# Batch softmax of a soft mixture of experts: its once-per-chunk vector work placed in single iterations, ahead of the first eviction of expert rows

## The chip, the cores and the metric

The kernel runs on one core of one Trainium2 chip. The metric is the device time of one execution in microseconds, and the smaller the better. The engines are named as in the profile: PE (TensorE, matmuls), PEld (its weight loads), DVE (VectorE), ACT (ScalarE), POOL (GpSimd) and SP (SyncE, which issues all DMAs).

## The reference, cut to what matters

A decoder layer over 64 sequences of 128 tokens and 256 features: windowed self-attention, differential cross-attention, and a soft mixture of 64 experts with 32 slots each, every part with a residual and a layer norm. The change touches the last part only:

```
logits   = einsum('bmd,dnp->bmnp', x, phi)              # 64 x 128 x (64*32)
dispatch = softmax(logits, axis=0)                      # over the batch
combine  = softmax(logits.reshape(b, m, n*p), axis=-1)  # over the 2048 slots
slots    = einsum('bmd,bmnp->bnpd', x, dispatch)
y        = einsum('bnpd,nde->bnpe', slots, W) + b
out      = einsum('bnpd,bmnp->bmd', y, combine)
```

The dispatch softmax needs, for each token and slot, a maximum and a sum over all 64 sequences. The combine softmax is made with a running row maximum over the slots.

## The kernel before

The first half (to about 2130 us) does the two attentions and leaves the normed activations in DRAM as fp16 pairs (high and low part). It is the same in both kernels. The second half is the expert stage. Its slots are cut into NCH = 16 chunks of 128 slots (4 experts), and the sequences into NQ = 16 groups of four, called quads. One iteration `t` of the software pipeline works on one quad in every stage, each at its own lag: logits of quad `t`, exponentials of the group sums at `E_LAG` = 5, dispatch weights at `D_LAG` = 22, slot sums at `S_LAG` = 23, expert products (y) and the transposed combine weights at 24, output product and accumulation at `O_LAG` = 25. There are 256 quads of chunks, so a chunk is 16 iterations; "iteration 5 of a chunk" below is a `t` with t mod 16 = 5.

Each engine has its own hand-written loop over `t`; an engine runs its instructions strictly in the order of that loop, and waits at semaphores in it. The order on PE in an iteration is: first half of the y products (L669 for the bias, L672), first half of the slot sums (L685), output product (L724, four products side by side), second half of y, second half of the slot sums, logits (L699), transposes of combine weights (L711). `expert_pair(y, half)` waits for `f_y_lo`, since both halves of y use one PSUM bank, and DVE's `y_lo` (L1271) is what frees it; before it ACT's `y_hi` (L906) reads the same bank. The slot sums work likewise with ACT's L912 and DVE's `slots_lo` (L1288). The first half of y also waits for the second `slots_lo` of the iteration before. The output product waits for L1299 (the low part of the transposed combine weights) and for the accumulation of the quad before.

DVE in an iteration: running maximum over the quads (L1208 or L1211), row maxima (L1213), L1299, `y_lo` and `slots_lo` for half 0, four accumulations (L1283), then `y_lo` and `slots_lo` for half 1. The work that comes once per four quads or once per chunk stands between them:

- the group maximum (L1219) every fourth iteration (0, 4, 8, 12 of a chunk), ahead of L1299
- `group_sums` (L1256) every fourth iteration (1, 5, 9, 13), after the accumulations
- `chunk_maxima` in iteration 0: L1226 new row maximum, L1232 maximum over the four groups, L1236 its negative, L1241 difference, L1243 copy, L1247 differences for the factors
- with the last `group_sums` of a chunk, in iteration 5: L1260 scaled sums, L1262 their sum, L1266 reciprocal
- `phi_lo` (L1199) in iteration 6, behind ACT's `phi_hi` (L881) of the same iteration

ACT takes the exponential of the factors (L947) in iteration 0, ahead of its copy of the logits (L961). POOL in an iteration: shift for dispatch (L1430), shift for the sums (L1443), product with the reciprocal (L1447), sum of the group (L1451, three iterations of four), low part of dispatch (L1454), and in four iterations of a chunk the low part of an expert's weights (L1418). SP loads the quads of x, the experts' weights and phi ahead of these.

## Time and profile before

| | us |
|---|---|
| median of three runs | 4509.82 (4499.0 to 4510.85) |
| profiled execution, its own time | 4497.06 |
| its span | 4495.3 |
| expert stage, first and last copy of logits (L961) | 2131.41 and 4221.71 |
| PE busy over the span | 3845.6 (86%) |
| DVE busy | 3472.9 (77%) |
| ACT busy | 3463.3 (77%) |
| POOL busy | 2525.9 (56%) |

Busy time is the time in which an instruction of that engine ran. The profile is of one execution, somewhat faster than the median of the other three. A matmul's record overlaps its neighbours', so a busy PE is one that was never without a matmul in flight.

### The profile page before, as it was taken

How to read it: one execution, taken by the hardware profiler on the slowest of the kernel's cores; microseconds unless marked ns; L12 is line 12 of the kernel's file. 1: busy time of each engine (PE TensorE's matmuls, PEld its weight loads, DVE VectorE, ACT ScalarE, POOL GpSimd, SP SyncE). 2: the span in 40 equal slices, each digit the busy share in tenths (PEclk: the TensorE clock that was granted, in tenths of full speed). 3: DMA queues.
4: the chain of work that ended last, by engine and by line, in shares of the span. 5: the costliest groups of instructions: out<-in, count | busy, mean ns of one | idle time of the engine just before them, and what ended most of it. 6: DMA issues, size and time to landing. Idle time of an engine off the chain costs nothing.

```text
span 4495.3 us, 152428 instructions
## 1 busy us (share of the span) xinstructions
PE 3845.6 (86%) x50434; PEld 3108.0 (69%) x50434; DVE 3472.9 (77%) x10770; ACT 3463.3 (77%) x11325; POOL 2525.9 (56%) x2126
## 2 busy tenths in 40 slices
PE   4888888888888888875699999999999999999882
PEld 3666666666666666653588888888888888888771
DVE  4877777777777777775578888888888888788766
ACT  4988888888888888885477777777777777777764
POOL 1444444444444444444677677677766777777741
PEclk9999999999999999997899999999999999999996
DMA  1222222222222222222444444344444444444324
GB/s 53 71 75 67 75 69 70 74 65 75 64 75 67 73 68 74 72 66 81 150 127 140 129 136 132 124 140 133 134 124 131 130 142 134 129 130 128 104 67 159
DMA packets 544476, 455.99 MB, mean 101 GB/s; under 512 B 45504, under 2 KB 535744, under 8 KB 544064
## 3 DMA queue, kind: packets, MB, share of 16 engines
q1 hardware_dynamic: 544064, 450.28, 32.6%
q8 instruction: 285, 4.67, 0.4%
q14 instruction: 127, 1.04, 0.1%
HBM read 391.38 MB, written 33.55 MB: 95 GB/s over the span
## 4 chain that ended last, share of the span: by engine, by line
PE 41%; ACT 18%; issue 16%; DVE 15%; POOL 6%; ACTq 2%; DVEq 1%; SPq 1%; DMA 1%; POOLq 0%
PE bank_score_b L672 10%; ACT arena L774 7%; PE bank_score_a L685 5%; PE bank_score_s L724 5%; PE bank_turn L699 4%; ACT arena L783 4%; PE bank_value L573 3%; PE bank_score_b L669 2%; PE bank_turn L484 2%; PE bank_score_s L517 2%; PE bank_turn L493 2%; PE bank_score_a L534 2%; DVE arena L1271 2%; ACT arena L792 2%; POOL arena L1454 1%
## 5 line engine op out<-in xcount | busy, mean ns | idle before, releaser
L672 PE MATMUL bank_score_b<-arena 128*128 128x256 f16 x6144 | 831.4, 277 | 0.0
L774 ACT ACTIVATE arena<-arena 128x128 f32<-128x128 f32 x2048 | 799.0, 410 | 1.3 <-DVE arena L1033 1.1
L1381 POOL TENSOR_TENSOR arena<-arena 128x512 f32<-128x512 f32 x256 | 266.1, 1040 | 803.0 <-DVE arena L1067 803.0
L672 PEld LDWEIGHTS bank_score_b<-arena 128*128 128x128 f16 x6144 | 609.7, 99 | 73.3
L1271 DVE TENSOR_TENSOR arena<-bank_score_b,arena 128x512 f16<-128x512 f32 x512 | 351.7, 687 | 249.8 <-ACT arena L906 244.0
L906 ACT ACTIVATE arena<-bank_score_b 128x512 f16<-128x512 f32 x512 | 303.5, 593 | 307.0 <-PE bank_score_b L672 307.0
L1009 DVE TENSOR_TENSOR arena<-bank_turn,arena 128x256 f16<-128x256 f32 (+3 forms) x704 | 331.2, 492 | 217.4 <-ACT arena L762 216.9
L762 ACT ACTIVATE arena<-bank_turn 128x256 f16<-128x256 f32 (+3 forms) x704 | 303.3, 443 | 218.6 <-PE bank_turn L484 123.2
L685 PE MATMUL bank_score_a<-arena 128*128 128x128 f16 x6144 | 440.3, 223 | 3.3 <-DVE arena L1288 1.8
L724 PE MATMUL bank_score_s<-arena 32*128 32x257 f16 x3072 | 387.5, 271 | 53.4 <-DVE arena L1299 53.4
L699 PE MATMUL bank_turn<-arena 128*128 128x128 f16 x6144 | 395.1, 222 | 43.2 <-DVE arena L1211 27.3
L1447 POOL TENSOR_TENSOR arena<-arena 128x512 f32<-128x512 f32 x256 | 324.8, 1269 | 188.0 <-ACT arena L925 168.5
L774 ACT ACTIVATION_READ_ACCUMULATOR arena<-arena (+1 forms) x2048 | 428.0, 209 | 0.0
L685 PEld LDWEIGHTS bank_score_a<-arena 128*128 128x128 f16 x6144 | 399.0, 100 | 17.8 <-DVE arena L1288 2.1
L1370 POOL TENSOR_TENSOR arena<-arena 128x1 f32<-128x1 f32 (+1 forms) x192 | 257.0, 1339 | 266.8 <-DVE arena L1089 266.7
L669 PE MATMUL bank_score_b<-arena 128*128 128x256 f16 x1024 | 285.9, 279 | 129.0 <-DVE arena L1288 117.9
L699 PEld LDWEIGHTS bank_turn<-arena 128*128 128x128 f16 x6144 | 362.7, 99 | 47.5 <-issue 27.5
L783 ACT ACTIVATE arena<-bank_score_s,arena 128x128 f32<-128x128 f32 x1024 | 361.8, 374 | 37.2 <-DVE arena L1027 37.2
L724 PE MATMUL bank_prob_s<-arena 32*128 32x257 f16 x3072 | 387.5, 271 | 0.0
L724 PE MATMUL bank_prob_c<-arena 32*128 32x257 f16 x3072 | 387.5, 271 | 0.0
L724 PE MATMUL bank_value<-arena 32*128 32x257 f16 x3072 | 387.4, 271 | 0.0
L1454 POOL TENSOR_TENSOR arena<-arena 128x512 f16<-128x512 f32 x256 | 297.1, 1161 | 127.2 <-ACT arena L938 127.2
(139 smaller groups left out, 11849.3 us busy)
## 6 DMA issues: line engine op xcount, KB each, us to landing
arena<-scratch_x2T SPq DMA_DIRECT2D x256, 512.0 KB, 4.7
arena<-scratch_x_parts SPq DMA_DIRECT2D x256, 512.0 KB, 3.9
arena<-in_mask_dram SPq DMA_DIRECT2D x256, 256.0 KB, 2.9
arena<-arena SPq DMA_DIRECT2D x1536, 16.0 KB, 1.8
arena<-in_x_dram SPq DMA_DIRECT2D x128, 128.0 KB, 2.7
arena<-in_w_ffn_dram SPq DMA_DIRECT2D x64, 256.0 KB, 4.2
arena<-in_ctx_dram SPq DMA_DIRECT2D x64, 128.0 KB, 2.6
scratch_x<-arena SPq DMA_DIRECT2D x64, 128.0 KB, 1.8
```

The lines of the kernel that those rows point to most:

```text
L669: mm(dst, f_pick[:, n:n + 1].broadcast_to([P, P]), f_bias_rows, start=True, stop=False)
L672: last = mm(dst, f_slT[:, y % 2, a, k, x_].rearrange("p b s -> p (b s)"), f_w[:, slot, p, k, x_, :], start=False, stop=k == DT - 1 and i == 2)
L685: last = mm(b_slots[:, j * P:(j + 1) * P], f_x[:, s % 2, j, a, e * P:(e + 1) * P], f_dp[:, s % 2, p, j, :], start=i == 0, stop=i == 2)
L699: last = mm(b_logits[:, j * P:(j + 1) * P], f_xt[:, l % 2, j, a, k, :], f_phi[:, l // NQ % 2, p, k, :], start=k + i == 0, stop=k == DT - 1 ...
L724: last = mm(b_out[b][:, 0:DA], f_cT[rows, o % 2, a, x_, :], f_y[rows, o % 2, p, x_, 0:DA], start=x_ + i == 0, stop=x_ == EC - 1 and i == 2)
L774: last = nc.scalar.activation(c_prob[:, r, :], c_prob[:, r, :], ACT.Exp, bias=c_negmax[:, r:r + 1], scale=-1.0, accum_out=one(c_sum[:, st. ...
L783: last = nc.scalar.activation(s_prob[:, h, :], bank["score_s"][:, j * S:(j + 1) * S], ACT.Exp, bias=s_negmax[:, h:h + 1], accum_out=one(s_ ...
L906: nc.scalar.activation(f_y[:, y % 2, HI, 2 * half:2 * half + 2, 0:D], in3(b_y[:, :], 2), COPY).then_inc(sig["f_y_hi"], 1)
L1009: nc.vector.tensor_tensor(dst, in3(src[:, 0:tiles * P], tiles), hi, ALU.subtract).then_inc(sig["turn_read"], 1)
L1271: nc.vector.tensor_tensor(f_y[:, y % 2, LO, part, 0:D], in3(b_y[:, :], 2), f_y[:, y % 2, HI, part, 0:D], ALU.subtract).then_inc(sig["f_y_l ...
L1447: pool.tensor_tensor(f_d, f_d, over_quad(f_rsum[:, d // NQ % 2]), ALU.mult).then_inc(sig["f_dispatch"], 1)
L1454: pool.tensor_tensor(f_dp[:, d % 2, LO], f_d, f_dp[:, d % 2, HI], ALU.subtract).then_inc(sig["f_dispatch_lo"], 1)
```

## The change

The once-per-chunk and once-per-group work of DVE is taken out of its places and put into one function, `between`, which stands behind L1299 and ahead of `y_lo(y, 0)`. In the same step

- the chunk's maxima go from iteration 0 to iteration 2 (`MAX_AT` = 18), their factor differences to iteration 3, ACT's exponential of the factors to iteration 4, the scaled sums to iteration 6, their sum and reciprocal to iteration 7
- `phi_lo` stands one iteration behind ACT's `phi_hi`, which itself goes from iteration 6 to 10 (`PHI_AT`), and the expert weights from iterations 9, 12, 15, 2 to 10, 13, 0, 3 (`W_FIRST`)
- the dispatch lag and all behind it grow by two iterations, `RINGQ` by two quads, and `f_chunkmax` is held twice, so that the next chunk's row maxima don't overwrite it

The arithmetic is the same.

```diff
@@ -259,7 +259,7 @@
         used[0] = 0
         DA = D + 1
         DY = D + 4
-        RINGQ = 25
+        RINGQ = 27
         acc = carve([B, DA])
         ffn_start = used[0]
         logits = carve([RINGQ, Q4, P])
@@ -288,12 +288,13 @@
         f_factor = carve([GROUPS, P])
         f_max, f_rsum = carve([2, P]), carve([2, P])
         f_sum = carve([P])
-        f_chunkmax, f_rowmax, f_newmax, f_rowdiff = (carve([B]) for _ in range(4))
+        f_rowmax, f_newmax, f_rowdiff = (carve([B]) for _ in range(3))
+        f_chunkmax = carve([2, B])
         f_neg, f_keep = carve([2, B]), carve([2, B])
         n_half = carve([16])
         NALL = NCH * NQ
 
-        E_LAG, D_LAG = GQ + 1, NQ + 6
+        E_LAG, D_LAG = GQ + 1, NQ + 8
         S_LAG, Y_LAG, C_LAG, O_LAG = D_LAG + 1, D_LAG + 2, D_LAG + 2, D_LAG + 3
         T_END = NALL + O_LAG
         assert C_LAG < RINGQ
@@ -303,7 +304,8 @@
             q = t - lag
             return q if 0 <= q < NALL else None
 
-        W_FIRST, W_EVERY, PHI_AT = 9, 3, 6
+        W_FIRST, W_EVERY, PHI_AT = 10, 3, 10
+        MAX_AT, DIFF_AT, FACTOR_AT, SCALE_AT, SUM_AT = (NQ + n for n in (2, 3, 4, 6, 7))
 
         def expert_at(t):
 
@@ -314,6 +316,10 @@
 
             c = (t - PHI_AT) // NQ + 1
             return c if (t - PHI_AT) % NQ == 0 and 0 < c < NCH else None
+
+        def chunk_at(t, offset):
+
+            return (t - offset) // NQ if t >= offset and (t - offset) % NQ == 0 and (t - offset) // NQ < NCH else None
 
         def one(ap):
             return ap.rearrange("p o n -> p (o n)")
@@ -942,12 +948,13 @@
                     y_hi(y, 1)
                 if s is not None:
                     slots_hi(s, 1)
-                if t % NQ == 0 and 0 < t <= NALL:
-                    act.wait_ge(sig["f_diff"], t // NQ)
+                n = chunk_at(t, FACTOR_AT)
+                if n is not None:
+                    act.wait_ge(sig["f_diff"], n + 1)
                     nc.scalar.activation(flat(f_factor), flat(f_factor), EXP).then_inc(sig["f_factor"], 1)
-                    if t > NQ:
-                        act.wait_ge(sig["f_rowdiff"], t // NQ - 1)
-                        nc.scalar.activation(f_keep[:, (t // NQ - 1) % 2], f_rowdiff, EXP).then_inc(sig["f_keep"], 1)
+                    if n:
+                        act.wait_ge(sig["f_rowdiff"], n)
+                        nc.scalar.activation(f_keep[:, n % 2], f_rowdiff, EXP).then_inc(sig["f_keep"], 1)
                 n, c = expert_at(t), phi_at(t)
                 if n is not None:
                     expert_hi(n)
@@ -1210,22 +1217,24 @@
                     dve.wait_ge(sig["f_max4"], l)
                     nc.vector.tensor_tensor(f_max4.rearrange("p q n -> p (q n)"), f_max4.rearrange("p q n -> p (q n)"), b_logits[:, :],
                                             ALU.max).then_inc(sig["f_max4"], 1)
-                nc.vector.reduce_max(f_chunkmax[:, k * Q4:(k + 1) * Q4], logits[:, l % RINGQ], AX.X).then_inc(sig["f_chunkmax"], 1)
-                if k % GQ == GQ - 1:
-                    j = k // GQ
-                    dve.wait_ge(sig["f_max4"], l + 1)
-                    if c:
-                        dve.wait_ge(sig["f_e_shifted"], (c - 1) * NQ + (j + 1) * GQ)
-                    nc.vector.reduce_max(f_group_max[:, j], f_max4.rearrange("p q n -> p n q"), AX.X).then_inc(sig["f_group_max"], 1)
+                nc.vector.reduce_max(f_chunkmax[:, c % 2, k * Q4:(k + 1) * Q4], logits[:, l % RINGQ], AX.X).then_inc(sig["f_chunkmax"], 1)
+
+            def group_max(l):
+
+                c, j = l // NQ, l % NQ // GQ
+                dve.wait_ge(sig["f_max4"], l + 1)
+                if c:
+                    dve.wait_ge(sig["f_e_shifted"], (c - 1) * NQ + (j + 1) * GQ)
+                nc.vector.reduce_max(f_group_max[:, j], f_max4.rearrange("p q n -> p n q"), AX.X).then_inc(sig["f_group_max"], 1)
 
             def chunk_maxima(c):
 
                 dve.wait_ge(sig["f_chunkmax"], (c + 1) * NQ)
                 if c:
                     dve.wait_ge(sig["f_rowmax"], c)
-                    nc.vector.tensor_tensor(f_newmax, f_rowmax, f_chunkmax, ALU.max).then_inc(sig["f_newmax"], 1)
+                    nc.vector.tensor_tensor(f_newmax, f_rowmax, f_chunkmax[:, c % 2], ALU.max).then_inc(sig["f_newmax"], 1)
                 else:
-                    nc.vector.tensor_copy(f_newmax, f_chunkmax).then_inc(sig["f_newmax"], 1)
+                    nc.vector.tensor_copy(f_newmax, f_chunkmax[:, c % 2]).then_inc(sig["f_newmax"], 1)
                 dve.wait_ge(sig["f_group_max"], (c + 1) * GROUPS)
                 if c >= 2:
                     dve.wait_ge(sig["f_d_shifted"], (c - 1) * NQ)
@@ -1241,6 +1250,9 @@
                     nc.vector.tensor_tensor(f_rowdiff, f_rowmax, f_newmax, ALU.subtract).then_inc(sig["f_rowdiff"], 1)
                     dve.wait_ge(sig["f_rowdiff"], c)
                 nc.vector.tensor_copy(f_rowmax, f_newmax).then_inc(sig["f_rowmax"], 1)
+
+            def factor_differences(c):
+
                 dve.wait_ge(sig["f_max"], c + 1)
                 if c:
                     dve.wait_ge(sig["f_scaled"], c)
@@ -1254,16 +1266,39 @@
                 if c and j == 0:
                     dve.wait_ge(sig["f_scaled"], c)
                 nc.vector.reduce_sum(f_group_sum[:, j], f_sum4[:, e // GQ % 2].rearrange("p q n -> p n q"), AX.X).then_inc(sig["f_group_sum"], 1)
-                if j == GROUPS - 1:
-                    dve.wait_ge(sig["f_group_sum"], (c + 1) * GROUPS)
-                    dve.wait_ge(sig["f_factor"], c + 1)
-                    nc.vector.tensor_tensor(f_factor, f_factor, f_group_sum, ALU.mult).then_inc(sig["f_scaled"], 1)
-                    dve.wait_ge(sig["f_scaled"], c + 1)
-                    nc.vector.reduce_sum(f_sum, f_factor.rearrange("p j n -> p n j"), AX.X).then_inc(sig["f_sum"], 1)
-                    dve.wait_ge(sig["f_sum"], c + 1)
-                    if c >= 2:
-                        dve.wait_ge(sig["f_dispatch"], (c - 1) * NQ)
-                    nc.vector.reciprocal(f_rsum[:, c % 2], f_sum).then_inc(sig["f_rsum"], 1)
+
+            def scaled_sums(c):
+
+                dve.wait_ge(sig["f_group_sum"], (c + 1) * GROUPS)
+                dve.wait_ge(sig["f_factor"], c + 1)
+                if c:
+                    dve.wait_ge(sig["f_sum"], c)
+                nc.vector.tensor_tensor(f_factor, f_factor, f_group_sum, ALU.mult).then_inc(sig["f_scaled"], 1)
+
+            def chunk_sum(c):
+
+                dve.wait_ge(sig["f_scaled"], c + 1)
+                if c:
+                    dve.wait_ge(sig["f_rsum"], c)
+                nc.vector.reduce_sum(f_sum, f_factor.rearrange("p j n -> p n j"), AX.X).then_inc(sig["f_sum"], 1)
+                dve.wait_ge(sig["f_sum"], c + 1)
+                if c >= 2:
+                    dve.wait_ge(sig["f_dispatch"], (c - 1) * NQ)
+                nc.vector.reciprocal(f_rsum[:, c % 2], f_sum).then_inc(sig["f_rsum"], 1)
+
+            def between(t, l, e):
+
+                if l is not None and l % GQ == GQ - 1:
+                    group_max(l)
+                if e is not None and e % GQ == GQ - 1:
+                    group_sums(e)
+                for offset, part in ((MAX_AT, chunk_maxima), (DIFF_AT, factor_differences), (SCALE_AT, scaled_sums), (SUM_AT, chunk_sum)):
+                    c = chunk_at(t, offset)
+                    if c is not None:
+                        part(c)
+                n = phi_at(t - 1)
+                if n is not None:
+                    phi_lo(n)
 
             def y_lo(y, half):
                 dve.wait_ge(sig["f_y_hi"], 2 * y + half + 1)
@@ -1290,7 +1325,7 @@
                                         f_slT[:, s % 2, HI, h].rearrange("p x b n -> p b x n"), ALU.subtract).then_inc(sig["f_slots_lo"], 1)
 
             phi_lo(0)
-            for t in range(T_END + 1):
+            for t in range(T_END):
                 l, e, s, y, turned, o = (quad_at(t, lag) for lag in (1, E_LAG + 1, S_LAG, Y_LAG, C_LAG + 1, O_LAG))
                 if l is not None:
                     maxima(l)
@@ -1298,6 +1333,7 @@
                     dve.wait_ge(sig["f_cT_hi"], turned + 1)
                     nc.vector.tensor_tensor(f_cT[:, turned % 2, LO].rearrange("p q m -> p (q m)"), b_cT[:, :],
                                             f_cT[:, turned % 2, HI].rearrange("p q m -> p (q m)"), ALU.subtract).then_inc(sig["f_cT_lo"], 1)
+                between(t, l, e)
                 if y is not None:
                     y_lo(y, 0)
                 if s is not None:
@@ -1305,13 +1341,6 @@
                 if o is not None:
                     for j in range(Q4):
                         accumulate(o, j)
-                if l is not None and l % NQ == NQ - 1:
-                    chunk_maxima(l // NQ)
-                if e is not None and e % GQ == GQ - 1:
-                    group_sums(e)
-                n = phi_at(t)
-                if n is not None:
-                    phi_lo(n)
                 if y is not None:
                     y_lo(y, 1)
                 if s is not None:
```

DVE's order at a chunk edge, before, from the row maxima of iteration 0 of a chunk (`...` leaves out the rest of the first half, up to the accumulations):

```order
L1213 TENSOR_REDUCE arena<-arena 128x4
L1219 TENSOR_REDUCE arena<-arena 128x128
L1299 TENSOR_TENSOR arena<-bank_turn,arena 128x512
...
L1226 TENSOR_TENSOR arena<-arena 128x64
L1232 TENSOR_REDUCE arena<-arena 128x128
L1236 TENSOR_SCALAR arena<-arena 128x64
L1241 TENSOR_TENSOR arena<-arena 128x64
L1243 COPY arena<-arena 128x64
L1247 TENSOR_TENSOR arena<-arena 128x512
L1271 TENSOR_TENSOR arena<-bank_score_b,arena 128x2x256
L1288 TENSOR_TENSOR arena<-bank_score_a,arena 128x4x4x32
```

DVE's order in the changed kernel, iteration 2 of a chunk and the start of iteration 3 (L1334 was L1299, L1306 was L1271, L1323 was L1288; L1235 to L1252 were L1226 to L1243, L1259 was L1247):

```order
L1220 TENSOR_REDUCE arena<-arena 128x4
L1334 TENSOR_TENSOR arena<-bank_turn,arena 128x512
L1235 TENSOR_TENSOR arena<-arena 128x64
L1241 TENSOR_REDUCE arena<-arena 128x128
L1245 TENSOR_SCALAR arena<-arena 128x64
L1250 TENSOR_TENSOR arena<-arena 128x64
L1252 COPY arena<-arena 128x64
L1306 TENSOR_TENSOR arena<-bank_score_b,arena 128x2x256
L1323 TENSOR_TENSOR arena<-bank_score_a,arena 128x4x4x32
...
L1334 TENSOR_TENSOR arena<-bank_turn,arena 128x512
L1259 TENSOR_TENSOR arena<-arena 128x512
L1306 TENSOR_TENSOR arena<-bank_score_b,arena 128x2x256
L1323 TENSOR_TENSOR arena<-bank_score_a,arena 128x4x4x32
```

The group maximum no longer stands ahead of L1299, the maxima stand ahead of the first `y_lo` and not the second, and the factor differences have gone to the next iteration.

DVE's order where the sums of a chunk end, before (from the last accumulations of iteration 5):

```order
L1283 SCALAR_TENSOR_TENSOR arena<-arena,bank_prob_s 128x257
L1283 SCALAR_TENSOR_TENSOR arena<-arena,bank_value 128x257
L1256 TENSOR_REDUCE arena<-arena 128x128
L1260 TENSOR_TENSOR arena<-arena 128x512
L1262 TENSOR_REDUCE arena<-arena 128x128
L1266 RECIPROCAL arena<-arena 128x128
L1271 TENSOR_TENSOR arena<-bank_score_b,arena 128x2x256
L1288 TENSOR_TENSOR arena<-bank_score_a,arena 128x4x4x32
```

and in the changed kernel the scaled sums in iteration 6 (L1276 was L1260):

```order
L1220 TENSOR_REDUCE arena<-arena 128x4
L1334 TENSOR_TENSOR arena<-bank_turn,arena 128x512
L1276 TENSOR_TENSOR arena<-arena 128x512
L1306 TENSOR_TENSOR arena<-bank_score_b,arena 128x2x256
L1323 TENSOR_TENSOR arena<-bank_score_a,arena 128x4x4x32
```

The four instructions that stood in one row ahead of the second `y_lo` stand in iterations 5, 6 and 7 of the changed kernel, each time ahead of the first.

## Rows read from the trace of the kernel before

A row of a timeline is start, duration, engine, line, operation, output and input with their shapes, count, and in brackets how long the engine was idle before it and what ended that. A row of windows is the stretch, its length, the busy time (and instructions) of PE, PEld, DVE, ACT and POOL, TensorE's granted clock as a share of full speed, and the DMA share and GB/s.

**Rows 1.** Windows: most of the expert stage, and one ordinary iteration of it.

```profile
2226.00:4222.00 1996.00, 1846.40 (x29621) 1635.49 (x29620) 1621.08 (x2798) 1466.91 (x3111) 1421.87 (x1158) 0.98 0.42 132
...
2719.58:2727.33 7.75, 7.75 (x130) 6.93 (x129) 6.47 (x12) 6.71 (x14) 4.28 (x5) 1.00 0.47 138
```

**Rows 2.** Waits of PE in 2226:4222: total us, times, longest.

```profile
PE bank_score_b L669 <- DVE arena L1288: 89.1, 41, 2.8
PE bank_score_s L724 <- DVE arena L1299: 50.9, 57, 0.9
PE bank_score_b L669 <- DVE arena L1271: 8.3, 44, 0.2
```

**Rows 3.** Timeline, ACT: logits copies of iterations 24 and 255 (start, us).

```profile
2229.34 0.60 ACT L961 ACTIVATE arena<-bank_turn 128x512 f32<-128x512 f32 x1 [0.74 <-PE bank_turn L699]
...
4221.71 0.60 ACT L961 ACTIVATE arena<-bank_turn 128x512 f32<-128x512 f32 x1 [0.23 <-PE bank_turn L699]
```

**Rows 4.** Timeline: DVE, POOL and PE in an ordinary iteration (iteration 2, chunk 5).

```profile
2721.41 0.68 DVE L1299 TENSOR_TENSOR arena<-bank_turn,arena 128x512 f16<-128x512 f32 x1
2722.21 0.69 DVE L1271 TENSOR_TENSOR arena<-bank_score_b,arena 128x512 f16<-128x512 f32 x1
...
2721.26 1.27 POOL L1447 TENSOR_TENSOR arena<-arena 128x512 f32<-128x512 f32 x1 [1.21 <-ACT arena L925]
2723.45 1.28 POOL L1451 TENSOR_TENSOR arena<-arena 128x512 f32<-128x512 f32 x1 [0.92 <-ACT arena L933]
2724.67 1.17 POOL L1454 TENSOR_TENSOR arena<-arena 128x512 f16<-128x512 f32 x1
...
2723.58 0.28 PE L669 MATMUL bank_score_b<-arena 128*128 128x256 f16 x1
```

**Rows 5.** Timeline: the first `y_lo` and second half of y after an expert's weights.

```profile
2730.76 0.69 DVE L1271 TENSOR_TENSOR arena<-bank_score_b,arena 128x512 f16<-128x512 f32 x1 [0.92 <-ACT arena L906]
...
2731.60 0.27 PE L669 MATMUL bank_score_b<-arena 128*128 128x256 f16 x1 [0.20 <-DVE arena L1271]
```

**Rows 6.** Timeline, chunk edge (iteration 0): DVE, POOL, then PE.

```profile
2707.07 0.45 DVE L1226 TENSOR_TENSOR arena<-arena 128x64 f32<-128x64 f32 x1
2707.45 1.04 DVE L1232 TENSOR_REDUCE arena<-arena 128x128 f32<-128x512 f32 x1
2708.42 0.51 DVE L1236 TENSOR_SCALAR arena<-arena 128x64 f32<-128x64 f32 x1
...
2709.09 1.14 DVE L1243 COPY arena<-arena 128x64 f32<-128x64 f32 x1
2710.16 0.68 DVE L1247 TENSOR_TENSOR arena<-arena 128x512 f32<-128x512 f32 x1
...
2706.28 1.16 POOL L1454 TENSOR_TENSOR arena<-arena 128x512 f16<-128x512 f32 x1
...
2708.84 1.35 POOL L1443 TENSOR_TENSOR arena<-arena 128x512 f32<-128x512 f32 x1
...
2712.09 0.28 PE L669 MATMUL bank_score_b<-arena 128*128 128x256 f16 x1 [2.56 <-DVE arena L1288]
```

**Rows 7.** Timeline: end of a chunk's sums (iteration 5), DVE, then PE.

```profile
2751.58 1.06 DVE L1262 TENSOR_REDUCE arena<-arena 128x128 f32<-128x512 f32 x1
...
2753.55 0.63 DVE L1271 TENSOR_TENSOR arena<-bank_score_b,arena 128x512 f16<-128x512 f32 x1
...
2754.83 0.28 PE L669 MATMUL bank_score_b<-arena 128*128 128x256 f16 x1 [2.61 <-DVE arena L1288]
```

**Rows 8.** Windows: just behind the pauses of rows 7 and 6.

```profile
2755.05:2758.46 3.41, 3.41 (x22) 2.65 (x20) 1.51 (x3) 0.60 (x1) 0.00 (x0) 0.50 0.15 53
2711.80:2715.20 3.40, 3.11 (x58) 2.79 (x62) 2.85 (x6) 2.63 (x6) 1.26 (x1) 1.00 0.32 107
```

**Rows 9.** Timeline, ACT: two copies of logits in the filling pipeline.

```profile
2204.32 0.60 ACT L961 ACTIVATE arena<-bank_turn 128x512 f32<-128x512 f32 x1
...
2207.37 0.58 ACT L961 ACTIVATE arena<-bank_turn 128x512 f32<-128x512 f32 x1
```

## The prediction

> **What bounds the kernel now.** I read the windows first. Over most of the expert stage PE is busy 1846.4 of 1996.0 us, and in an ordinary iteration 7.75 of 7.75 [rows 1]: PE sets the pace, and DVE has 7.75 - 6.47 = 1.28 us to spare. So only what makes PE stand still, or slows its clock, can be won. The copies of the logits of iterations 24 and 255 are 4221.71 - 2229.34 = 1992.4 us apart [rows 3]. That is 231 iterations, and at 7.75 they would take 1790.3. The excess is 202 us, 14.0 per chunk of 16 iterations.
>
> The waits of PE say where most of it is: 89.1 us for the second `slots_lo` ahead of the first half of y, 50.9 us for L1299 ahead of the output product (57 times, that is 0.9 each, where the group maximum stands ahead of L1299), and 8.3 us for `y_lo` ahead of the second half of y [rows 2]. They make 148. The timelines show the pieces of the 89.1: at a chunk edge PE stands 2.56 us behind the maxima [rows 6], and where the sums end 2.61 us [rows 7]. Behind the second of these the granted clock is 0.50 for 3.41 us, that is 1.2 and not 2.4 GHz, with PE busy all the time; behind the first it is 1.00 in chunk 5 [rows 8]. At half speed 3.41 us hold 1.7 us of work, so such a stretch costs 1.7. The mean clock of the stage, 0.98 [rows 1], makes 0.02 x 1996 / 0.5 = 80 us at half speed, or 23 such stretches, 1.6 per chunk: one at the sums and one at about every other edge. At 1.7 each they are 40 of the 202 - 148 = 54 us left.
>
> **What is removed.** The group maximum no longer holds L1299 (50.9 us). The maxima, differences, scaled sums and reciprocal no longer hold the second `slots_lo` (89.1). The two chains in which DVE, ACT and DVE again waited within one iteration (factors in iteration 0, phi in iteration 6) are cut, since each part now has an iteration to itself.
>
> **What the new place costs.** All of it is now put between L1299 and the first `y_lo`. In an ordinary iteration L1299 starts at 2721.41 and takes 0.68, and the next instruction starts some 0.08 before the end of one (L1232 0.07 before that of L1226 [rows 6]), so 0.60 behind: `y_lo` could start at 2722.01. It starts at 2722.21, held by ACT [rows 4]. The second half of y starts at 2723.58. Where an expert's weights hold ACT, `y_lo` starts at 2730.76 and the second half of y at 2731.60, 0.84 later, having waited 0.20 [rows 5]. So `y_lo` must start by 2723.58 - 0.84 = 2722.74 to hold nobody: a piece that takes X on DVE costs PE X - (2722.74 - 2722.01) = X - 0.73. Behind it, the accumulations and second `y_lo` have the same delay and DVE's idle time of the iteration to make it up, so I count no second pause; what is queued behind the pieces are both evictions and the accumulations, and PE's second half of y waits for the first of them.
>
> - *Group maxima and group sums.* A reduction of 512 columns takes 2708.42 - 2707.45 = 0.97 to the next start [rows 6]: 0.25 each, eight per chunk, 2.0. (In iterations 1 and 4 this coincides with ACT's own delay by an expert and covers it.)
> - *Differences and scaled sums.* L1247 takes 0.68 [rows 6], so 0.60 each by themselves, so nothing. But both read two SBUF operands, and rows show such instructions waiting for POOL: at the chunk edge L1226 works on 64 columns and ends at 2707.52, just behind POOL's L1454 (2706.28 + 1.16 = 2707.44); L1243, another 64 columns, takes 1.14 and ends at 2710.23, behind POOL's L1443 (2708.84 + 1.35 = 2710.19) [rows 6]. At the new place POOL is in L1447 until 2721.26 + 1.27 = 2722.53 [rows 4], 0.52 into the piece. X is 0.52 + 0.60 = 1.12: 0.39 each, 0.8 for the two.
> - *Sum and reciprocal.* From 2751.58 to the `y_lo` at 2753.55, 1.97 [rows 7]: 1.24.
> - *Maxima.* At the edge L1226 to L1247 took 2710.16 - 2707.07 = 3.09 [rows 6]. At the new place the first waits for L1447 (0.52), the reduction follows (0.97), and the negative would start at 2722.01 + 0.52 + 0.01 + 0.97 = 2723.51. POOL starts L1451 at 2723.45 and runs back to back with L1454 until 2725.84 [rows 4]. The negative then waits for L1451, and the copy for L1454, as at the edge for two POOL instructions in a row. The next start is about 2725.88, so X = 3.87 and the pause 3.14. If the negative gets in ahead of L1451, a gap of 0.06, only the copy waits, until 2724.8, and the pause is 2.0. I take the longer, by the starts as they are.
> - *Clock.* A pause of 2.61 brought half clock in each chunk, and one of 2.56 in about half of them, by the 1.6 per chunk above [rows 6, 7]. For 3.14 in three of four I add 0.75 x 1.7 = 1.25; for 2.0 it would be 0.5; for 1.24 and less nothing.
> - *Experts and phi.* ACT's delay by an expert costs 0.2 to 0.25 in one later iteration [rows 5] as before; with `phi_lo`, which also has two SBUF operands and lands in such an iteration, 1.0 in all beside the two covered above.
>
> The sum is 2.0 + 0.8 + 1.24 + 3.14 + 1.25 + 1.0 = 9.4 per chunk against 14.0.
>
> The Trainium skill (SBUF — State Buffer, "Who interferes with whom") states that VectorE's second port pair is shared with GpSimd under an exclusive lock: copies, `tensor_scalar` and any instruction with two SBUF inputs block until the other is done, while `tensor_reduce` never does. The trace agrees, with the 0.45 and 1.14 us for 64 columns above. By mere durations instead (0.38 + 0.97 + 0.2 for each of the three small ones) the maxima would be 2.0 long and pause PE 1.2 us; by the rule 3.1.
>
> **Longer lags.** Two more iterations fill the pipeline, at 2207.37 - 2204.32 = 3.05 each [rows 9]. Two more drain it, and two fewer run in full; a draining one lacks the logits but I price it at a full 7.75, so the rest cancels: +6.1. Against it, the edges that fall in filling and draining gain too: a chunk's 4.6 or more, and in the fill the chains of DVE and ACT are cut. I take +6.1 - 6.1 = 0, from -3 to +6.
>
> **The sum.** 229 iterations are 14.3 chunks: 9.4 x 14.3 = 135 against 202, a gain of 67 us. The profiled execution took 4497.1, so it would take 4430. The three timed runs stand higher, at a median of 4509.8; the mean of all four is 4504, from which it would take 4437. I put the forecast between the two, at 4434. The other cases are reckoned from 4504.
>
> **The rivals.**
>
> 1. *The negative gets in ahead of L1451.* The same, with a pause of 2.0 and less half clock: 9.4 - 1.14 - 0.75 = 7.5 per chunk, 107 in all, a gain of 95: 4504 - 95 = 4409. For it speaks that the margin is 0.06 us, and that the pauses ahead of it may shift POOL against DVE by more than that; against it that by the rows POOL is first.
> 2. *Nearly all is hidden.* If POOL holds nobody and the clock stays up, the maxima cost 1.2, the differences nothing: 5.5 per chunk, a gain of 123: 4381. Against it stands L1243's 1.14 for 64 columns [rows 6].
> 3. *There is no slack at the new place (slower).* If ahead of `y_lo` every piece costs its whole length, as when the accumulations and second `y_lo` can't make up what the first lost, each of the 13 pieces of a chunk costs 0.73 more, 9.5 per chunk: 9.4 + 9.5 = 18.9, 270 us against 202, 4504 + 68 = 4572. It decides from the point where half of the 0.73 is gone (67 / (13 x 14.3) = 0.36). Against it: `y_lo` started 0.80 later in rows 5 than by DVE alone and PE waited 0.20 only, and DVE has 1.28 to spare.
> 4. *No change.* Slack of about 0.4 instead of 0.73, or half clock behind several of the small pauses too (each 1.7; 4.6 / 1.7, three more per chunk would eat the gain). Against it: 57 pauses of 0.9 for L1299 [rows 2] left the mean clock of the stage at 0.98 [rows 1].
>
> **How the numbers follow.** The forecast, with a pause of about 3 us for the maxima: 0.55, its own range 4415 to 4460. Rival 1: 0.25. Rival 2: 0.10. Rival 3: 0.04. Rival 4, 4495 to 4515: 0.06. The range runs from 4390, which takes in rival 1 with its 15 us for an uncertain tail and slack, to 4460, which takes in a fall of the clock in every chunk and 0.1 us more on each piece. A difference under 0.3% (13.5 us) can't be told from none here: faster by more 0.92, within 0.04, slower by more 0.04.
>
> **What would show it.** In the profile after, L1334 (was L1299) should release PE's output product without a wait (50.9 us gone), and the wait for the second `slots_lo` (89.1) should fall to a few us. In their place PE should wait for `y_lo` (L1306) ahead of the second half of y: 0.2 or so eight times per chunk, 1.2 once, 3.1 once, together some 90 us in the 14 chunks. The copy L1252 or the negative L1245 should take over 1 us. Half clock should stand once per chunk, behind the maxima. The prediction is wrong if PE's waits for other releasers grow, if the ordinary iteration is no longer 7.75, or if the pause behind the maxima is not 2 to 3.2 us.

## The result and the profile after

The changed kernel takes 4383.4 us (median of four, 4382.2 to 4387.2) against 4509.2 before: the ratio is 0.9727, with an interval of 0.9710 to 0.9744. It is 126 us faster, 7 us below the forecast's range. The sign and what bounds the kernel were right. The size was not: 67 us were forecast, above all because one wait of DVE for POOL did not come.

The profiled executions differ by 114.9 us of span. Cores view, before, after, and a second trace of the kernel before (span, mean granted clock):

```profile
core 0: 4495.3 us, clock 0.942
```
```profile
core 0: 4380.4 us, clock 0.950
```
```profile
core 0: 4507.5 us, clock 0.939
```

The expert stage again, cut at its copies of logits (L968 after): iterations 0, 26 and 255. Filling lasts until every part of the pipeline has work (iteration 24 before, 26 after); from there to iteration 255 the iterations are full; the rest is draining.

```profile
2132.97 0.60 ACT L968 ACTIVATE arena<-bank_turn 128x512 f32<-128x512 f32 x1 [4.48 <-PE bank_turn L705]
...
2230.90 0.60 ACT L968 ACTIVATE arena<-bank_turn 128x512 f32<-128x512 f32 x1
...
4101.01 0.60 ACT L968 ACTIVATE arena<-bank_turn 128x512 f32<-128x512 f32 x1 [0.74 <-PE bank_turn L705]
```

| us | before | after |
|---|---|---|
| start to iteration 0 | 2131.4 | 2133.0 |
| filling: to iteration 24, 26 | 97.9 | 97.9 |
| full: 231, 229 iterations | 1992.4 | 1870.1 |
| excess: what the full iterations take over 7.75 each | 202 | 95 |
| draining: from 255 to the end | 273.6 | 279.4 |

So 107 us come out of the excess of [rows 3], two full iterations less are 15.5, and draining gives 5.8 back. Windows view of the 229 full iterations after (the same columns as the first of [rows 1]):

```profile
2230.90:4101.01 1870.11, 1798.17 (x29314) 1604.91 (x29313) 1598.73 (x2774) 1445.64 (x3077) 1404.76 (x1148) 1.00 0.44 140
```

The waits of PE in 2226:4222, against [rows 2]: the 50.9 us for the low part of the combine weights are gone, and so are the 89.1 for the second `slots_lo` (L1323 after). The 14.9 us that this view still shows for it are 15 waits behind 4101, in the draining, which this window takes in after and not before. In their place stands the first `y_lo` (L1306): 67.7 us in 147 waits, 65.9 in 143 of them in the full iterations.

```profile
PE bank_score_b L675 <- DVE arena L1306: 67.7, 147, 2.0
...
PE bank_score_b L675 <- DVE arena L1323: 14.9, 15, 1.1
```

The maxima in iteration 2 of chunk 6, timeline of DVE, POOL, then PE. They answer to [rows 4] and [rows 6]:

```profile
2811.96 0.68 DVE L1334 TENSOR_TENSOR arena<-bank_turn,arena 128x512 f16<-128x512 f32 x1
2812.55 0.61 DVE L1235 TENSOR_TENSOR arena<-arena 128x64 f32<-128x64 f32 x1
2813.08 1.04 DVE L1241 TENSOR_REDUCE arena<-arena 128x128 f32<-128x512 f32 x1
2814.05 0.17 DVE L1245 TENSOR_SCALAR arena<-arena 128x64 f32<-128x64 f32 x1
2814.15 0.20 DVE L1250 TENSOR_TENSOR arena<-arena 128x64 f32<-128x64 f32 x1
2814.39 1.15 DVE L1252 COPY arena<-arena 128x64 f32<-128x64 f32 x1
2815.46 0.68 DVE L1306 TENSOR_TENSOR arena<-bank_score_b,arena 128x512 f16<-128x512 f32 x1
...
2811.81 1.27 POOL L1476 TENSOR_TENSOR arena<-arena 128x512 f32<-128x512 f32 x1 [0.41 <-ACT arena L931]
2814.12 1.36 POOL L1480 TENSOR_TENSOR arena<-arena 128x512 f32<-128x512 f32 x1 [1.04 <-ACT arena L939]
2815.45 1.15 POOL L1483 TENSOR_TENSOR arena<-arena 128x512 f16<-128x512 f32 x1
...
2816.28 0.27 PE L675 MATMUL bank_score_b<-arena 128*128 128x256 f16 x1 [1.95 <-DVE arena L1306]
```

L1235 waits for POOL's L1476 as foreseen (0.61 for 64 columns). But the negative L1245 starts 0.07 ahead of L1480 and takes 0.17; only the copy L1252 waits, until L1480 is done at 2815.48. The row is 2.91 long and not 3.87, and the pause 1.95. From L1334 to L1480 it is 2.16 us here, and from L1299 to L1451 2.04 in [rows 4]: DVE stands 0.12 further ahead of POOL, enough to win by 0.07 what the forecast had lost by 0.06.

Sum and reciprocal in iteration 7, then a group maximum in iteration 8 (DVE, PE), against [rows 7] and the 0.9 of [rows 2]:

```profile
2854.40 1.05 DVE L1283 TENSOR_REDUCE arena<-arena 128x128 f32<-128x512 f32 x1
...
2856.35 0.63 DVE L1306 TENSOR_TENSOR arena<-bank_score_b,arena 128x512 f16<-128x512 f32 x1
...
2857.12 0.27 PE L675 MATMUL bank_score_b<-arena 128*128 128x256 f16 x1 [1.08 <-DVE arena L1306]
...
2863.29 1.06 DVE L1228 TENSOR_REDUCE arena<-arena 128x128 f32<-128x512 f32 x1
2864.24 0.70 DVE L1306 TENSOR_TENSOR arena<-bank_score_b,arena 128x512 f16<-128x512 f32 x1
...
2865.09 0.27 PE L675 MATMUL bank_score_b<-arena 128*128 128x256 f16 x1 [0.16 <-DVE arena L1306]
```

1.95 us of work pause PE 1.08, 0.95 pause it 0.16, the maxima's 2.91 pause it 1.95. So the slack ahead of the first `y_lo`, the work that fits there before PE stands, is 0.79 to 0.96 us; 0.73 was forecast. The clock is the other part. The traces' list of granted clocks has 22 stretches of 3.41 us at half clock (granted clock 0.50, 1.2 and not 2.4 GHz) in the full iterations before and 3 after. By the iterations in which they lie, each costs some 1.65 us (iteration 2 of a chunk lasts 9.88 us without and 11.54 with one). In the full iterations PE's waits fell from 148.3 to 65.9, by 82 us, and 19 stretches fewer are 31: the two account for the 107 to within 7 us.

### The profile page after: what moved, and what is told of

It reads as the page before. It is cut to its first block, busy times and chain, and to the rows that moved or that the text cites. A ratio compares the mean times of both kernels' runs of the same rounds, so it can differ in the third digit from the quotient of the medians.

```text
span 4380.4 us, 152441 instructions
## 1 busy us (share of the span) xinstructions
PE 3814.0 (87%) x50434; PEld 3090.7 (71%) x50434; DVE 3463.9 (79%) x10770; ACT 3458.3 (79%) x11325; POOL 2522.3 (58%) x2126
## 4 chain that ended last, share of the span: by engine, by line
PE 41%; ACT 19%; DVE 19%; issue 13%; POOL 3%; ACTq 2%; DVEq 1%; DMA 1%; SPq 1%; POOLq 0%
PE bank_score_b L678 10%; ACT arena L780 7%; PE bank_turn L705 6%; PE bank_score_a L691 5%; ACT arena L789 4%; PE bank_value L579 3%; DVE arena L1306 3%; PE bank_score_b L675 3%; PE bank_turn L490 2%; PE bank_score_s L523 2%; PE bank_score_s L730 2%; PE bank_turn L499 2%; PE bank_score_a L540 2%; DVE arena L1334 2%; ACT arena L968 2%
## 5 line engine op out<-in xcount | busy, mean ns | idle before, releaser
L678 PE MATMUL bank_score_b<-arena 128*128 128x256 f16 x6144 | 813.7, 273 | 0.0
L1306 DVE TENSOR_TENSOR arena<-bank_score_b,arena 128x512 f16<-128x512 f32 x512 | 352.0, 688 | 192.0 <-ACT arena L912 190.7
L691 PE MATMUL bank_score_a<-arena 128*128 128x128 f16 x6144 | 428.8, 220 | 5.4 <-POOL arena L1483 3.0
L1476 POOL TENSOR_TENSOR arena<-arena 128x512 f32<-128x512 f32 x256 | 327.7, 1280 | 176.4 <-ACT arena L931 176.2
L691 PEld LDWEIGHTS bank_score_a<-arena 128*128 128x128 f16 x6144 | 388.0, 98 | 17.6 <-POOL arena L1483 3.1
L675 PE MATMUL bank_score_b<-arena 128*128 128x256 f16 x1024 | 280.5, 274 | 98.5 <-DVE arena L1306 67.7
```

Source lines behind the costliest of these rows:

```text
L675: mm(dst, f_pick[:, n:n + 1].broadcast_to([P, P]), f_bias_rows, start=True, stop=False)
L678: last = mm(dst, f_slT[:, y % 2, a, k, x_].rearrange("p b s -> p (b s)"), f_w[:, slot, p, k, x_, :], start=False, stop=k == DT - 1 and i == 2)
L691: last = mm(b_slots[:, j * P:(j + 1) * P], f_x[:, s % 2, j, a, e * P:(e + 1) * P], f_dp[:, s % 2, p, j, :], start=i == 0, stop=i == 2)
L1306: nc.vector.tensor_tensor(f_y[:, y % 2, LO, part, 0:D], in3(b_y[:, :], 2), f_y[:, y % 2, HI, part, 0:D], ALU.subtract).then_inc(sig["f_y_l ...
L1476: pool.tensor_tensor(f_d, f_d, over_quad(f_rsum[:, d // NQ % 2]), ALU.mult).then_inc(sig["f_dispatch"], 1)
```

## The experiments

Ratios are to the kernel before, run beside them; times are medians.

| kernel | us | ratio (interval) |
|---|---|---|
| place_only | 4463.8 | 0.9909 (0.9892 to 0.9926) |
| spread_only | 4373.0 | 0.9711 (0.9694 to 0.9728) |
| lags_only | 4510.8 | 1.0018 (1.0008 to 1.0027) |
| group_max_alone | 4472.7 | 0.9928 (0.9912 to 0.9945) |
| late_negative | 4417.5 | 0.9806 (0.9790 to 0.9823) |
| copy_as_reduction | 4361.9 | 0.9681 (0.9665 to 0.9698) |
| rows_apart | 4353.1 | 0.9663 (0.9647 to 0.9679) |
| rows_apart_late | 4335.2 | 0.9621 (0.9605 to 0.9637) |
| sum_apart | 4321.9 | 0.9591 (0.9575 to 0.9607) |

### The place alone, and the spreading alone

place_only, against the changed kernel:

```diff
-        RINGQ = 27
+        RINGQ = 25
-        E_LAG, D_LAG = GQ + 1, NQ + 8
+        E_LAG, D_LAG = GQ + 1, NQ + 6
-        W_FIRST, W_EVERY, PHI_AT = 10, 3, 10
-        MAX_AT, DIFF_AT, FACTOR_AT, SCALE_AT, SUM_AT = (NQ + n for n in (2, 3, 4, 6, 7))
+        W_FIRST, W_EVERY, PHI_AT = 9, 3, 6
+        MAX_AT, DIFF_AT, FACTOR_AT, SCALE_AT, SUM_AT = (NQ + n for n in (0, 0, 0, 5, 5))
```

> Everything stands ahead of the first y_lo as in the changed kernel, but in the iterations, with the lags, expert and phi places of the kernel before (maxima and differences in iteration 0 behind the group maximum, all sums in iteration 5); only phi_lo stays one iteration behind phi_hi. Theory 'split' (the gain comes from the parts having iterations of their own, and the place only has slack of 0.85 us, by the pauses of the changed kernel): group maximum, maxima and differences together take 0.97 + 2.9 + 0.6 = 4.5 us, a pause of 3.6, the sums 0.97 + 1.07 + 1.97 = 4.0, a pause of 3.2, both with half clock (1.7 each); with six single pieces at 0.2 and the experts' 1.1 that is 12.4 per chunk against 14.0 before, a gain of some 25 us: 4485. Theory 'place' (the place next to the first eviction is what makes the gain): more than two thirds of the 125 us, below 4425.

spread_only, against the changed kernel:

```diff
                     dve.wait_ge(sig["f_cT_hi"], turned + 1)
...
-                between(t, l, e)
                 if y is not None:
                     y_lo(y, 0)
...
                         accumulate(o, j)
+                between(t, l, e)
                 if y is not None:
                     y_lo(y, 1)
```

> The changed kernel's iterations and lags, but the function of the pieces stands behind the accumulations, where the maxima and sums stood before. Theory 'split': the slack there was about 1.1 us (a group sum of 0.97 cost 0.0 to 0.02 there before), against 0.85 at the new place; single pieces cost 0, the maxima (2.9) 1.8, sum and reciprocal (1.97) 0.9, experts 1.1: 3.8 per chunk against 6.7, so faster than the changed kernel by some 35 us: 4350. Theory 'place': the second y_lo has less slack than the first, most of the gain is lost, above 4440.

The place alone gains 0.9%, the spreading alone 2.9%, no less than the change as made with its 2.7%. "Split" holds, "place" falls: once the pieces have iterations of their own, the new place adds nothing. In place_only PE stands 2.88 us at the sums, and at the maxima 3.38 in 5 of the 14 chunks of full iterations and 4.4 in the other 9. First a chunk with 3.38, then one with 4.41 (of each POOL, DVE, PE):

```profile
2835.57 1.35 POOL L1480 TENSOR_TENSOR arena<-arena 128x512 f32<-128x512 f32 x1
2835.59 0.21 DVE L1250 TENSOR_TENSOR arena<-arena 128x64 f32<-128x64 f32 x1
...
2838.32 0.27 PE L675 MATMUL bank_score_b<-arena 128*128 128x256 f16 x1 [3.38 <-DVE arena L1306]
...
2882.32 0.27 PE L675 MATMUL bank_score_b<-arena 128*128 128x256 f16 x1 [2.88 <-DVE arena L1306]
```
```profile
2698.99 1.26 POOL L1480 TENSOR_TENSOR arena<-arena 128x512 f32<-128x512 f32 x1
2698.99 1.33 DVE L1250 TENSOR_TENSOR arena<-arena 128x64 f32<-128x64 f32 x1
...
2702.76 0.37 PE L675 MATMUL bank_score_b<-arena 128*128 128x256 f16 x1 [4.41 <-DVE arena L1306]
```

The difference L1250 and POOL's L1480 start within 0.02 us of each other. In 5 chunks all pass and the pause is 3.38; in 5 L1250 waits out L1480 (1.33), and in 4 it passes but L1259 waits out the next of POOL (1.69): 4.4. The pauses at maxima and at sums each have half clock behind them in 13 of 14 chunks. The gain was 41 us, where 25 were expected. spread_only came out 23 us above its expectation: its maxima take 3.46 us and not 2.9, for there both L1245 and L1250 wait for POOL, and pause PE 2.33 us, and six iterations of a chunk still last 0.2 to 0.3 more than 7.75. Its rows (DVE, then PE):

```profile
2807.75 0.52 DVE L1245 TENSOR_SCALAR arena<-arena 128x64 f32<-128x64 f32 x1
2808.19 1.34 DVE L1250 TENSOR_TENSOR arena<-arena 128x64 f32<-128x64 f32 x1
2809.56 0.20 DVE L1252 COPY arena<-arena 128x64 f32<-128x64 f32 x1
```
```profile
2811.01 0.28 PE L675 MATMUL bank_score_b<-arena 128*128 128x256 f16 x1 [2.33 <-DVE arena L1323]
```

### The longer lags alone

Against the kernel before:

```diff
-        RINGQ = 25
+        RINGQ = 27
-        E_LAG, D_LAG = GQ + 1, NQ + 6
+        E_LAG, D_LAG = GQ + 1, NQ + 8
```

> The kernel before with dispatch and all behind it two iterations later and a ring of 27 quads. By the prediction's prices: two filling iterations of 3.05, two draining ones of 7.53 in place of two full ones of 7.75, +5.7 us: 4515. Rival: the longer lags uncouple the end of a chunk's sums (iteration 5) from the first dispatch that needs the reciprocal, now two iterations later and not the next, so that the pause of 2.61 with POOL's wait for it shrinks; then a gain of 10 to 25 us.

0.18% slower, 0.08 to 0.27. By the copies of logits, filling takes 5.1 us more, the draining behind iteration 255 15.0 more, two full iterations 15.5 less: +4.6, close to the price. Its full iterations have 12.4 us more excess than those of the kernel before besides: four more stretches of half clock (26 for 22), some 6.6 us, and 6.2 us more of waits for the second `slots_lo` (95.3 for 89.1). The rival falls, no wait shrank.

### The group maximum alone

Against the kernel before:

```diff
-                if k % GQ == GQ - 1:
-                    j = k // GQ
...
                                             f_cT[:, turned % 2, HI].rearrange("p q m -> p (q m)"), ALU.subtract).then_inc(sig["f_cT_lo"], 1)
+                if l is not None and l % GQ == GQ - 1:
+                    group_max(l)
```

> The kernel before with the group maximum alone moved behind L1299, ahead of the first y_lo. If each costs 0.2 there and not 0.9: 57 times 0.7, a gain of 40 us: 4469. Rival: the same DVE work gives the 0.9 back at the second half of y, no gain (within 8 us of before).

0.72% faster, some 32 us for the 40. The waits for L1299 are gone from the trace. Iterations 4, 8 and 12 of a chunk last 7.96 and not 8.72; but in iteration 0 the maxima follow, and PE stands 3.30 to 3.82 us in one pause where it stood 0.94 and then 2.56 to 2.76. Behind this pause comes half clock in 14 of 14 chunks, where it came in 8 before; in all the full iterations have 92 us of it for 75, and the 17 us more cost the 8 that are missing.

### The race for the port

late_negative, and copy_as_reduction, each against the changed kernel:

```diff
+        f_pad = carve([NCH])
...
+                nc.vector.reduce_max(f_pad[:, c:c + 1], f_chunkmax[:, c % 2], AX.X)
                 dve.wait_ge(sig["f_newmax"], c + 1)
```
```diff
-                nc.vector.tensor_copy(f_rowmax, f_newmax).then_inc(sig["f_rowmax"], 1)
+                nc.vector.reduce_max(f_rowmax, f_newmax.rearrange("p (b o) -> p b o", o=1), AX.X).then_inc(sig["f_rowmax"], 1)
```

> The changed kernel with one more small reduction (64 columns, its result unused) ahead of the negative of the row maxima, some 0.15 to 0.2 us. Theory 'race' (the forecast's pause of 3.1 us was wrong only because the negative got to the shared port 0.07 us ahead of POOL's L1480): the negative now waits for L1480 and the copy for L1483, each over 0.5 us; the pause of PE ahead of the second half of y goes from 1.95 to about 3.1 us, half clock follows it in most chunks and not in 3 of 14, together +16 to +40 us on the changed kernel: 4400 to 4424. Rival 'work' (only the work on DVE counts): the pause goes to 2.1, no more than +4 us: 4387.

> The changed kernel with the copy of the new row maxima (1.14 us for 64 columns) done as a maximum over one element each, the same values. If the copy's 1.14 is a wait for POOL's L1480 and reductions do not wait for POOL, it takes 0.2 and the pause of PE goes from 1.95 to about 1.0, -0.95 in 15 chunks and no half clock: -14 to -19 us, 4366. Rival (the 1.14 is the copy's own, or a reduction waits as well): no change, 4383.

late_negative is 34 us slower than the changed kernel. 0.13 us of added work made 1.1 us of pause, here in iteration 2 of chunk 6 (DVE, POOL, PE, and a windows row of the half clock behind it):

```profile
2820.16 0.21 DVE L1243 TENSOR_REDUCE arena<-arena 128x1 f32<-128x64 f32 x1
2820.29 0.18 DVE L1247 TENSOR_SCALAR arena<-arena 128x64 f32<-128x64 f32 x1
2820.38 1.29 DVE L1252 TENSOR_TENSOR arena<-arena 128x64 f32<-128x64 f32 x1
2821.71 1.05 DVE L1254 COPY arena<-arena 128x64 f32<-128x64 f32 x1
...
2820.25 1.35 POOL L1482 TENSOR_TENSOR arena<-arena 128x512 f32<-128x512 f32 x1 [1.05 <-ACT arena L940]
2821.56 1.15 POOL L1485 TENSOR_TENSOR arena<-arena 128x512 f16<-128x512 f32 x1
...
2823.50 0.27 PE L676 MATMUL bank_score_b<-arena 128*128 128x256 f16 x1 [3.05 <-DVE arena L1308]
```
```profile
2824.10:2827.51 3.41, 3.41 (x26) 2.82 (x25) 2.11 (x5) 0.68 (x2) 1.27 (x2) 0.50 0.00 0
```

In this chunk the negative (L1247) still slips through, starting 0.04 after POOL's record does. The difference L1252 is the one that waits, and the copy L1254 waits for the next. So it goes in 10 of the 14 chunks. In the other 4 the negative itself waits, as forecast, though it starts no later, as in this one:

```profile
3086.58 1.27 POOL L1482 TENSOR_TENSOR arena<-arena 128x512 f32<-128x512 f32 x1 [1.05 <-ACT arena L940]
3086.61 1.28 DVE L1247 TENSOR_SCALAR arena<-arena 128x64 f32<-128x64 f32 x1
```

Either way the sum is the forecast's: two POOL instructions in a row, a pause of 3.04 to 3.23, half clock in every chunk (14 stretches). Its full iterations have an excess of 129.7 us, 9.1 per chunk; the forecast had 9.4. "Work" falls.

copy_as_reduction is 21 us faster than the changed kernel. The same values written by a reduction take 0.22 us though POOL is at work, where the copy took 1.15:

```profile
2802.89 0.22 DVE L1252 TENSOR_REDUCE arena<-arena 128x64 f32<-128x64 f32 x1
...
2802.63 1.35 POOL L1480 TENSOR_TENSOR arena<-arena 128x512 f32<-128x512 f32 x1 [1.06 <-ACT arena L939]
...
2803.85 0.27 PE L675 MATMUL bank_score_b<-arena 128*128 128x256 f16 x1 [1.01 <-DVE arena L1306]
```

So the time was a wait and not the copy's own, and a reduction does not wait. That is the rule of the Trainium skill (SBUF — State Buffer, "Who interferes with whom") in both halves. No stretch of half clock is left in its full iterations.

### Versions that beat both

rows_apart, against the changed kernel, with `row_maxima` holding the rest of `chunk_maxima` without the copy:

```diff
-        f_rowmax, f_newmax, f_rowdiff = (carve([B]) for _ in range(3))
+        f_rowdiff = carve([B])
+        f_newmax = carve([2, B])
-        MAX_AT, DIFF_AT, FACTOR_AT, SCALE_AT, SUM_AT = (NQ + n for n in (2, 3, 4, 6, 7))
+        MAX_AT, DIFF_AT, FACTOR_AT, SCALE_AT, SUM_AT, ROW_AT = (NQ + n for n in (2, 3, 4, 6, 7, 10))
```

> A candidate: the changed kernel with the chunk's maxima parted. The maximum over the groups stays in iteration 2; new row maxima, negative and difference go to iteration 10 and the copy is gone (the row maxima are held twice), the exponential of the difference on ACT goes there too. If a piece costs what is over its slack of 0.85 to 0.9 us: 0.2 for the one, 0.3 for the other, in place of 2.13 in iteration 2, and no half clock: -1.6 x 15 - 5 = -29 us, 4354. Rival (the pause moves whole to iteration 10, where phi and an expert's weights also are): no gain.

Here new row maxima, negative and difference run in iteration 10, and ACT's exponential of the difference with them. rows_apart_late has `between` behind the accumulations besides, with `row_maxima` alone ahead of the first `y_lo`.

> Both candidates at once: rows_apart, with everything but the row maxima behind the accumulations as in spread_only. By the pieces of spread_only (single pieces cost nothing there, its maxima 2.47 per chunk) -2.2 x 15 for the maxima and -5 to -8 for the clock on spread_only's 4373: 4334. Rival: as rows_apart gains, no more: 4354.

sum_apart, against rows_apart_late (`chunk_sum` is split, and the reciprocal becomes `chunk_reciprocal`):

```diff
+                c = chunk_at(t, SUM_AT)
+                if c is not None:
+                    chunk_sum(c)
                 if y is not None:
                     y_lo(y, 0)
...
-                for offset, part in ((MAX_AT, chunk_maxima), (DIFF_AT, factor_differences), (SCALE_AT, scaled_sums), (SUM_AT, chunk_sum)):
+                for offset, part in ((MAX_AT, chunk_maxima), (DIFF_AT, factor_differences), (SCALE_AT, scaled_sums), (SUM_AT, chunk_reciprocal)):
```

> The fastest so far (row maxima apart, the other pieces behind the accumulations) with the sum of the factors ahead of the first y_lo and its reciprocal behind the accumulations of the same iteration 7. If both places have their own slack, limited together by DVE's idle 1.28 us of an iteration: 1.84 - 1.28 = 0.56 in place of 0.92, -0.3 to -0.9 in 15 chunks: -5 to -13 us on 4335. Rival (one slack only, shared): no gain.

4353, 4335 and 4322 us: the first two within 1.2 us of what was expected, the last at the far end of it. Each place has its own slack: sum and reciprocal made iterations 7 and 8 together 0.95 us longer than 7.75 each in rows_apart_late, and 0.28 in sum_apart, where the expectation's bound by DVE's idle time had left 0.56. sum_apart is 4.1% faster than the kernel before and leaves 35 us of excess in the full iterations.

### Second traces

> The kernel before, unchanged, for a second trace of it. Its runs lie between 4497 and 4513 us. If half clock behind the pauses of 2.56 us makes that spread, this trace has 22 stretches of half clock in the stage per 4497 us and one more per 1.65 us above it, with all pauses the same. Rival: other pauses or transfers differ.

> The changed kernel, unchanged, for a second trace. The negative is ahead of POOL's L1480 by 0.07 us in each chunk of the first trace; if that is the rule and no luck of one run, it is again, with a pause of 1.95 us in each chunk, few stretches of half clock (0 to 4) and 4380 to 4388 us. Rival: in some chunks the negative waits, the pause is 3.1 and the time above 4390.

The second trace of the kernel before took 12.3 us more than the first. Its expectation asked for one more stretch of half clock per 1.65 us, some seven, with all pauses the same. It has two more in the full iterations (24 for 22), some 3.3 us, and PE waits 4.8 us longer for the second `slots_lo` (93.9 for 89.1). These two make up the 8.1 us that its full iterations took more. The other 4.2 lie ahead of the stage (+3.0), in filling (-0.9) and in draining (+2.1), where half clock lasted 10, 7 and 7 us longer. So the expectation missed: half clock is a part of the spread, longer waits are another, and what brings either in one run and not the next is open. The second trace after (4381.6 us) has the pause of 1.95 in each chunk and four stretches of half clock; the negative gets in ahead of POOL in all 14 chunks of both traces.

## Why the prediction was right or wrong

- **PE sets the pace, and L1299's waits go: right.** [rows 1, 2] against the waits after.
- **A piece costs PE what is over the slack ahead of the first `y_lo`: right.** The slack is 0.79 to 0.96, not 0.73. With that all pieces but the maxima cost 4.4 us per chunk, where 5.0 were forecast: 9.6 us in 14.3 chunks. Differences and scaled sums (L1259, L1276) took 0.99 each to the next start and not 1.12, but more than the 0.60 that they take alone: POOL does hold them.
- **"The negative then waits for L1451, and the copy for L1454": wrong.** This is the step that failed. One POOL instruction is waited for and not two, the pause is 1.95 and not 3.14: 17 us. late_negative shows that the price was right for the other outcome. The start of POOL's L1451 had been carried over from iteration 2 of the kernel before, 2.00 to 2.04 us behind L1299, and the forecast hung on 0.06 of it. In iteration 2 of the changed kernel L1480 starts 2.16 to 2.18 behind L1334 in all 14 chunks. That is the distance of an iteration that stands two behind one with an expert's weights (2.11 to 2.28 in iterations 11 and 14 before, 12 and 15 after; 2.00 where no weights are near), and the change had moved such weights from iteration 15 to 0. No run moved them alone, so that this made the 0.12 is likely and not shown.
- **Clock, "three of four": wrong, as a consequence.** Behind a pause of 1.95 half clock came in 3 of 14 chunks (4 in the second trace), behind one of 3.04 to 3.23 in 14. At 1.65 each that is 0.35 per chunk and not 1.25: 13 us. Rival 1 had 0.5 for this pause.
- **Longer lags, "I take +6.1 - 6.1 = 0": mis-sized.** It was 97.9 - 97.9 - 15.5 + 5.8 = -9.7. The lags alone cost 4.6 (lags_only), near the +6.1; the edges in filling and draining saved 14.3 and not 6.1. Part of that is half clock again: in the filling it lasted 24 us before and 7 after.
- **The base.** 17 + 13 + 9.6 make up the 40 us between the 67 and the 107 of the full iterations; with the 9.7, and 1.6 lost ahead of the stage, the profiled executions are explained: 114.9. The remaining 11 lie in the profiled execution of the kernel before: at 4497.1 it is the fastest of all its runs on record, 12 us below the median of the four beside the changed kernel. Why is open. The mean clock does not tell: two other runs of it, of 4497.5 and 4513.4 us, both have 0.940. The changed kernel's runs stand within 5 us of each other.
- **Rivals.** Rival 1 was the mechanism that came; its sum of 95 lacked the slack and the edges, and its time of 4409 the base. Rival 2 named the time, 4381, by luck: it had POOL hold nobody, and the copy waited 1.15 us for it in every chunk. No change and no slack fall: place_only and the changed kernel both have pauses shorter than their pieces by 0.8 to 1.0 us.

## What to carry to other kernels

Where the bound engine waits for another only at some points, give once-per-chunk work to many iterations in pieces below the slack at those points; a piece that fits costs nothing (a group sum behind the accumulations leaves iteration 6 of spread_only at 7.76), one long row costs its excess and then the clock. If a copy or a two-operand instruction on DVE can meet POOL, price it by POOL's instruction and both ways; a reduction that writes the same values is free of it. A forecast that hangs on 0.1 us between two engines is two forecasts, and its range has to hold both with their consequences.

## What the runs showed of the hardware

- Small additions can cost many times their length: 0.13 us of DVE work in one iteration of sixteen made 1.1 us of pause, and half clock (1.65 us) in 14 of 14 chunks instead of 3, 34 us in all.
- Half clock behind pauses of PE, in the 14 chunks of full iterations: 1.01 to 1.09 us, none; 1.95, 3 (4 in the second trace); 2.33 (spread_only), 3; 2.56 to 2.76 at the edges before, 8 (12 in lags_only); 2.61 at the sums before, 14, but 11 in group_max_alone; 2.88 (place_only), 13; 3.04 to 3.23 (late_negative), 14. It grows with the pause, but the length alone does not decide it. Nearly all stretches in the full iterations last 3.41 us and cost some 1.65.
- When DVE and POOL instructions that can hold each other start within 0.05 us, their starts in the profile do not tell which one waits. L1247 in late_negative starts 0.03 to 0.05 behind POOL's record and gets through in 10 chunks of 14; in the other 4, at 0.04, it waits 1.27 us. L1250 in place_only starts 0.01 to 0.02 behind, gets through in 9 and waits 1.33 in 5. The kernel before had the same race at its edges: L1241 waits 1.33 in 7 chunks of 14, and the pause is 2.73 to 2.76 there, not the 2.56 of [rows 6].
